# A floor taken as a maximum over pairs, and the preparations of a local attention layer placed inside the global layer before it

**Profile.** How to read it: one execution, slowest core, us unless ns; L and a number is a source line. 1 busy time by engine, 2 the same in 40 slices (tenths; PEclk the granted TensorE clock), 3 DMA queues, 4 the chain that set the end, 5 groups by cost and what they waited for, 6 DMA issues and landing times.

```text
span 1600.8 us, 44412 instructions
## 1 busy us (share of the span) xinstructions
PE 1471.2 (92%) x15904; PEld 1195.4 (75%) x15904; DVE 1360.7 (85%) x3272; ACT 1236.8 (77%) x3857; POOL 1024.7 (64%) x1012
## 2 busy tenths in 40 slices
PE   5999995899999999999699979999999999996997
PEld 3776763688888888888578858888888887874886
DVE  4787866999999999999567779999999999984776
ACT  3666662799999999999644449999999999984786
POOL 4344345788888888888321168888888888871455
PEclk9999997999999999999899979999999999997999
DMA  5000001111111122111111211211211111111132
GB/s 164 5 1 1 1 1 22 39 44 43 43 43 44 43 46 45 44 43 42 37 31 40 53 32 43 46 43 44 46 44 43 44 43 44 44 37 33 41 73 74
DMA packets 125817, 66.09 MB, mean 41 GB/s; under 512 B 89460, under 2 KB 108832, under 8 KB 125600
## 3 DMA queue, kind: packets, MB, share of 16 engines
q1 hardware_dynamic: 125600, 63.24, 17.1%
HBM read 8.92 MB, written 4.19 MB: 8 GB/s over the span
## 4 chain that ended last, share of the span: by engine, by line
PE 39%; DVE 36%; issue 16%; ACT 7%; POOL 1%; ACTq 0%; POOLq 0%; DVEq 0%
DVE wnegmax L939 10%; DVE ss L913 9%; DVE region L923 9%; PE PS L1102 7%; PE PS L1349 5%; PE PS L1104 5%; PE PS L1167 5%; ACT region L583 5%; PE PS L1103 5%; PE PS L1140 4%; PE PS L1155 2%; PE PS L1123 2%; DVE hT_lo L905 2%; DVE region L934 2%; DVE ys L957 2%
## 5 line engine op out<-in xcount | busy, mean ns | idle before, releaser
L448 POOL TENSOR_TENSOR rr<-ss,half_neg 128x16 f32<-128x16 f32 x128 | 372.7, 2912 | 173.4 <-DVE region L934 173.0
L600 ACT ACTIVATE region<-PS,wnegmax 128x128 f32<-128x128 f32 x1024 | 364.7, 383 | 15.5 <-DVE wnegmax L939 1.6
L426 POOL TENSOR_TENSOR region<-region 128x512 f32<-128x512 f32 x256 | 323.4, 1284 | 33.1 <-DVE region L923 33.1
L923 DVE TENSOR_TENSOR region<-PS,tab 128x1024 f32<-128x1024 f32 x256 | 312.1, 1219 | 30.2 <-ACT region L583 16.4
L600 ACT ACTIVATION_READ_ACCUMULATOR region<-PS,wnegmax 128x1 f32 x1024 | 228.3, 223 | 0.0
L1102 PE MATMUL PS<-w_qkv_hi,hT_hi 128*128 128x512 f32 x384 | 179.9, 468 | 26.7 <-DVE hT_lo L905 14.8
L583 ACT ACTIVATE region<-PS 128x512 f32<-128x512 f32 x256 | 154.0, 601 | 53.7 <-PE PS L1104 53.5
L950 DVE TENSOR_TENSOR region<-region,PS 128x512 f32<-128x512 f32 x256 | 175.9, 687 | 8.8
L939 DVE TENSOR_REDUCE wnegmax<-PS 128x4 f32<-128x512 f32 x256 | 173.6, 679 | 10.1 <-PE PS L1274 10.1
L1234 PE MATMUL PS<-ident,region 128*128 128x128 f32 x1024 | 156.6, 276 | 19.2 <-DVE region L950 17.4
L615 ACT ACTIVATE region<-PS 128x512 f32<-128x512 f32 x256 | 156.6, 612 | 22.2 <-PE PS L1234 22.2
(11 more groups left out here) (129 smaller groups left out, 3287.1 us busy)
## 6 DMA issues: line engine op xcount, KB each, us to landing
region<-region SPq DMA_DIRECT2D x254, 128.0 KB, 2.3
xs<-in_L_attn_x SPq DMA_DIRECT2D x8, 512.0 KB, 4.0
region<-ys SPq DMA_DIRECT2D x128, 32.0 KB, 1.7
region<-ys SPq DMA_DIRECT2D x32, 128.0 KB
out<-ys SPq DMA_DIRECT2D x16, 256.0 KB, 2.3
region<-ys SPq DMA_DIRECT2D x128, 28.0 KB, 1.8
region<-ys SPq DMA_DIRECT2D x32, 112.0 KB
region<-ys SPq DMA_DIRECT2D x128, 3.8 KB, 1.9
```

Source lines behind the costliest of these rows:

```text
L426: return pool.tensor_tensor(halves(rsum[:, s * INNER:(s + 1) * INNER]), halves(terms[:, s, 0, :]), halves(terms[:, s, 1, :])[:, :, ::-1, : ...
L448: pool.tensor_tensor(rr[:], ss[:, t % 2, :], half_neg[:], ALU.pow).then_inc(S["rr_ok"], 1)
L600: last = A(wprob[:, r, g, :], bank(3 + r, P, g * P), ACT.Exp, bias=wnegmax[:, h:h + 1], accum_out=wrowsum[:, u, 4 * r + g:4 * r + g + 1])
L923: V.tensor_tensor(terms[:, s].rearrange("p a (h d) -> p a h d", d=DH), bank(s).rearrange("p (h d) -> p h d", d=DH).unsqueeze(1).broadcast_ ...
```

**Timings so far.**

| what | value |
|---|---|
| time, median of 3 runs | 1601.89 us (1600.43 to 1602.56) |
| the profiled execution's own time | 1602.58 us |
| its span in the trace | 1600.8 us |
| TensorE (PE) busy | 1471.2 us, 92% |
| VectorE (DVE) busy | 1360.7 us, 85% |
| ScalarE (ACT) busy | 1236.8 us, 77% |
| GpSimd (POOL) busy | 1024.7 us, 64% |
| chain that ended last, by engine | PE 39%, DVE 36%, issue 16%, ACT 7%, POOL 1% |

**Computes.**

```python
x = x + _layernorm(attn_ref(_layernorm(x), W, b))        # global, causal, 1 head of 128
x = x + _layernorm(ffn_ref(_layernorm(x), ...))           # two local layers, DEPTH = 2

# one local layer; x is (8, 1024, 128)
h = shift_token(x)                                        # upper 64 channels come from the row before
q, k, v = split(h @ wqkv, 3)                              # 3 x 512, as 8 heads of 64
q = q / max(norm(q), 1e-12) * q_scale
k = k / max(norm(k), 1e-12) * k_scale
q, k = rotary_xpos(q, k)                                  # q*cos*scale + rotate_half(q)*sin*scale, ...
o = local_attention(q * 8, k, v)                          # a window of 64 sees itself and the one before
x = x + o @ wo
h = (layernorm(shift_token(x)) * lg + lb) @ w1 + b1
a, g = split(h, 2)
x = x + (a * gelu(g)) @ w2 + b2
```

**Change tried.** It has two parts. The floor of the sums of squares, an elementwise maximum with a constant, becomes a reduction by maximum over pairs of a sum and that constant. And the rotation tables, the split of the q, k and v weights and the shift, transpose and split of tile 0 are made during the last two sequences of the global layer, in parts, with the last layer norms of the global layer placed into the first two local slots. The feed-forward weights are loaded and split at other places as well, and `h_in` has another place in memory.

```diff
+        sums = sb("sums", [P, 2 * HEADS, 2])
 ...
+            load_ff_weights(0)                       # SyncE, after the loads of the constants
 ...
-                sp.wait_ge(S["stream"], 2 * l + 1)
-                load_ff_weights(l)
 ...
+                    if l and t == 2:
+                        sp.wait_ge(S["stream"], 2 * l + 1)
+                        load_ff_weights(l)
 ...
+            pool.memset(sums[:], NORM_MIN2)
 ...
-            for s in (SLOTS - 2, SLOTS - 1):
-                slot_norms(s, s % 2, min(s - 2, TILES))
+            slot_norms(SLOTS - 2, 0, SLOTS - 4)
 ...
+                    if l == 0 and t == 0:
+                        slot_norms(SLOTS - 1, 1, SLOTS - 3)
 ...
+            def first_h():                           # ScalarE, in the last tile of the global layer
+                act.wait_ge(S["xt_ps"], 1)
+                A(hT_hi[:, 0, :], bank(7, P), ACT.Copy).then_inc(S["h_hi"], 1)
 ...
-            for t in (TILES - 2, TILES - 1):
-                o_apply(t, t % TPB, t + 2)
+            o_apply(TILES - 2, TPB - 2, TILES)
 ...
+                    if l == 0 and t == -2:
+                        o_apply(TILES - 1, TPB - 1, TILES + 1)
 ...
+            def table_part(i):
+                V.tensor_tensor(tab[:, i], base[:, i], qks[:], ALU.mult).then_inc(S["tab_part"], 1)
+
+            def weights_part(i):
+                c = slice((i % 3) * INNER, (i % 3 + 1) * INNER)
+                if i < 3:
+                    V.tensor_copy(w_qkv_hi[:, c], w_qkv[:, c]).then_inc(S["w_part"], 1)
+                else:
+                    dve.wait_ge(S["w_part"], i - 2)
+                    V.tensor_tensor(w_qkv_lo[:, c], w_qkv[:, c], w_qkv_hi[:, c].bitcast(f32), ALU.subtract).then_inc(S["w_part"], 1)
+
+            def first_low():
+                dve.wait_ge(S["h_hi"], 1)
+                V.tensor_tensor(hT_lo[:, 0, :], bank(7, P), hT_hi[:, 0, :].bitcast(f32), ALU.subtract).then_inc(S["h_t"], 1)
 ...
                     slot_aggr(g, i % 2, which, g + 1)
+                    if bt == BATCH - 2:
+                        table_part(i)
+                    if bt == BATCH - 1 and i < 6:
+                        weights_part(i)
 ...
             first_attention(BATCH - 1, 1, more=False, last=True)
-
-            attention_weights_high(0)
-            dve.wait_ge(S["a_y"], 2 * TPB)
-            dve.sem_inc(S["h_go"], 1)                # now ahead of the last two sequences
+            first_low()
 ...
-            rotation_tables()
 ...
-            attention_weights_low(0)
 ...                                                  # the rest of this part is unchanged work, as
+            def last_sums():                         # residual sums and statistics of the last tiles
+            def last_norms():                        # the last three normalized tiles
 ...
-                    V.tensor_reduce(ss[:, t % 2, :], sq.rearrange("p (h d) -> p h d", d=DH), AX.X, ALU.add).then_inc(S["ss_sum"], 1)
+                    V.tensor_reduce(sums[:, :, 0], sq.rearrange("p (h d) -> p h d", d=DH), AX.X, ALU.add).then_inc(S["ss_sum"], 1)
                     dve.wait_ge(S["ss_sum"], G + 1)
-                    V.tensor_scalar(ss[:, t % 2, :], ss[:, t % 2, :], NORM_MIN2, None, ALU.max).then_inc(S["ss_ok"], 1)
+                    V.tensor_reduce(ss[:, t % 2, :], sums[:], AX.X, ALU.max).then_inc(S["ss_ok"], 1)
 ...
                         residual(t - 3)
-                    if t == 1:
+                    if l == 0 and t == -1:
+                        last_sums()
+                    if l == 0 and t == 0:
+                        last_norms()
+                    if t == 6:
                         ff_weights()
 ...
+                    if last and i == TPB - 1:        # TensorE, in the last tile of the global layer
+                        pe.wait_ge(*h_loaded(0, 0, 0))
+                        tr(bank(7, P), h_in[:, 0, :], ident[:]).then_inc(S["xt_ps"], 1)
 ...
-                pe.wait_ge(S["wa_lo"], l + 1)
+                pe.wait_ge(*((S["wa_lo"], l + 1) if l else (S["w_part"], 6)))
 ...
+                    if l == 0 and t == 0:
+                        pe.wait_ge(S["stream"], 1)
```

More of the change, by code:

```diff
@@ L117, in build_program @@
         hT_lo = sb("hT_lo", [P, 2, P], f32r)
-        h_in = part(2, DIM)
+        part(2 * DIM)
         sq = part(2 * INNER)
@@ L131, in build_program @@
         ss = sb("ss", [P, 2, 2 * HEADS])
+        sums = sb("sums", [P, 2 * HEADS, 2])
         rr = sb("rr", [P, 2 * HEADS])
         q_nrm = part(INNER)
+        h_in = part(2, DIM)
         wnegmax = sb("wnegmax", [P, HEADS])
@@ L172, in build_program @@
         turned = (5, 2)
-        names = """consts iota0 h_go w_in_ld wa_ld wf_ld x_ld zeroed n_step n_mv n_rstd ln_step ln_mv ln_rs x1_step a_xn ch_ps
+        names = """consts iota0 h_go w_in_ld tab_part w_part wa_ld wf_ld x_ld zeroed n_step n_mv n_rstd ln_step ln_mv ln_rs x1_step a_xn ch_ps
             ch_a ch_v a_sc a_nm a_exp a_pt a_pt_a a_pt_v a_pv a_o a_oap a_bcol dve_step pool_step stream h_ld0
@@ L546, in first_attention @@
                     A(pT[:, 0:n], bank(4, n), ACT.Copy).then_inc(S["a_pt_a"], 1)
+                    if last and i == TPB - 1:
+                        first_h()
                     if not last and i < 6:
@@ L632, in slot @@
                         exps(t - 1, 0)
-                    if here(t + 2):
+                    if here(t + 2) and l + t + 2:
                         h_evac(t + 2)
@@ L857, in _ @@
                 first_attention(2 * p + 1, 1)
+            dve.wait_ge(S["a_y"], 2 * TPB)
+            dve.sem_inc(S["h_go"], 1)
+            dve.wait_ge(S["consts"], 5 * DMA)
+            dve.wait_ge(S["wa_ld"], DMA * WA_LOADS)
             first_attention(BATCH - 2, 0, more=False)
             first_attention(BATCH - 1, 1, more=False, last=True)
-            attention_weights_high(0)
-            dve.wait_ge(S["a_y"], 2 * TPB)
-            dve.sem_inc(S["h_go"], 1)
+            first_low()
             T, B1 = TILES, BATCH - 1
@@ L866, in _ @@
             slot_stats(0, (T - 1, TPB - 1), None, (T - 4, B1, TPB - 4))
[L868 to L873, removed]
-            slot_aggr(T, 0, (O, Y), T + 1)
-            dve.wait_ge(S["dve_step"], 2)
@@ L876, in _ @@
-            dve.sem_inc(S["stream"], 1)
-            dve.wait_ge(S["consts"], 5 * DMA)
-            rotation_tables()
[L879 to L885, removed]
@@ L886, in _ @@
-            slot_aggr(T + 1, 1, (O, N, Y), T + 2)
-            attention_weights_low(0)
[L888 to L891, removed]
+            slot_aggr(T, 0, (O, Y), T + 1)
+            dve.wait_ge(S["w_part"], 6)
+            dve.wait_ge(S["tab_part"], TPB)
+            dve.sem_inc(S["wa_hi"], 1)
+            dve.sem_inc(S["wa_lo"], 1)
@@ new lines, in _ @@
+            dve.sem_inc(S["tab_ok"], 1)
+            def last_sums():
+                for k in (3, 2):
+                    x1_sum(B1, TPB - k, T - k)
+                dve.wait_ge(S["ln_rs"], T)
+                slot_apply(yt_(B1, TPB - 5), xt_(B1, TPB - 5), 1, Y).then_inc(S["a_y"], 1)
+                V.memset(wkT[:, :, 2 * P - WINDOW:], 0.0).then_inc(S["dve_step"], 1)
+                V.memset(wvs[WINDOW:P, 0, :], 0.0).then_inc(S["dve_step"], 1)
+                dve.wait_ge(S["dve_step"], 2)
+                dve.sem_inc(S["stream"], 1)
+                x1_sum(B1, TPB - 1, T - 1)
+                dve.wait_ge(S["ln_rs"], T + 1)
+                slot_apply(yt_(B1, TPB - 4), xt_(B1, TPB - 4), 0, Y).then_inc(S["a_y"], 1)
+                wait_then_go(S["x1_step"], T, 1)
+                for k, at in ((3, Y), (2, N), (1, O)):
+                    last = V.bn_stats(st3[:, 1, at, :], xt_(B1, TPB - k))
+                last.then_inc(S["ln_step"], 1)
+                slot_aggr(T + 1, 1, (O, N, Y), T + 2)
@@ L893, in _ @@
+            def last_norms():
+                dve.wait_ge(S["ln_rs"], T + 2)
+                for k, at in ((3, Y), (2, N), (1, O)):
+                    slot_apply(yt_(B1, TPB - k), xt_(B1, TPB - k), 1, at).then_inc(S["a_y"], 1)
+                dve.wait_ge(S["a_y"], TILES)
             for l in range(0, DEPTH):
@@ L964, in slot @@
                         rotate(t, 0)
-                    if here(t + 1):
+                    if here(t + 1) and l + t + 1:
                         h_low(t + 1)
@@ L1188, in xt @@
                     pe.wait_ge(*h_loaded(l, t, u))
+                    if G == 1:
+                        pe.wait_ge(S["a_o"], TILES)
                     if G >= 2:
```

**Effect.** Change in run time: -2.6%.

| | before | after |
|---|---|---|
| time, median of 4 runs each | 1601.49 us | 1560.49 us (1558.68 to 1561.72) |
| ratio, 95% interval | | 0.9743 (0.9726 to 0.976) |
| the profiled execution's own time | 1602.58 us | 1559.56 us |
| its span | 1600.8 us | 1557.8 us |
| one tile in the local slots | 7.89 us | 7.64 us |

The kernel became faster by 41 us, 2.6%. The last row of the table is the distance between the starts of the sums of squares of two neighbouring tiles, as a mean over 48 tiles of the first local layer.

The account below looks back on a forecast made before the run. VectorE was taken to set the pace in the local slots, with TensorE close behind. Floor 24 us plus seam 8 less 1 for the parts in the global layer gave 31 us, so 1571 us, between 1560 and 1585.

Parts of the forecast that it names:

- The mechanism of the floor: Local slots: VectorE's elementwise maximum of 16 numbers (0.43 us) is held until GpSimd's additions end; a reduction isn't held.
- The size of one such step: Local slots: the row maximum starts about 0.11 us behind the floor, not 0.34, removing 0.23 us in each of 128 tiles.
- the discount for TensorE: Local slots: of TensorE's 0.25 us idle a tile, part is handshakes that stay; 0.19 a tile counted, 24 us, not 29.
- The seam: Between global layer and first local slots: tables and weight parts leave this stretch; about 8 us kept at full pace.
- the moved feed-forward work: Feed-forward weights loaded and split at other places: nets zero.
- That tile 1 would come some 9 us earlier: At the seam: tile 1's products, which started at 270.97 us, come some 9 us earlier.
- The expectation that 1 us of this would be lost later: After the seam: of tile 1's some 9 us, about 8 us are kept at full pace.
- The cost of the parts: Global layer: parts placed there mostly fill VectorE's waits (0.54 and 0.98 us before two maxima) and cost about 1 us.
- The rival: TensorE's order already binds the slots, parts delay global maxima about 5 us, seam given back: 1607 us; slower had chance 0.02.

**Why the prediction was right, and which terms of it were too small.**

**The main cause** is the floor of the sums of squares: made as a reduction and with nothing else changed, it took 29.0 of the 41 us (1571.57 us against 1600.52). The moved preparations gave the rest: with the elementwise floor put back and all of them kept, the kernel took 1587.73 us, 12.8 us less than before.

**The mechanism of the floor was right.** The prediction said that VectorE sets the pace in the local slots, and that its elementwise maximum of 16 numbers is held until GpSimd lets go, since it ended just behind GpSimd's additions. In the kernel before, all 128 such operations started while one of the additions ran, and 125 of them ended about 0.03 us after it (median length 0.43 us). The unchanged instruction took 0.16 us when it was only placed one operation later, behind the additions, and the kernel then took 1554.82 us, 45.7 us less than before. About 0.27 us a tile of that is the hold, and 0.12 comes from the new order, in which no operation waits for the sum just ahead of it. As a reduction it takes 0.186 us beside the same additions. By the Trainium skill, "SBUF — State Buffer", section "Who interferes with whom", VectorE's `tensor_scalar` can take ports that it shares with GpSimd, and whoever comes second is blocked for the other's whole instruction, while `tensor_reduce` on this chip never contends; these traces agree, with 0.43 against 0.16 us for the first and 0.186 us for the second. Which property of the elementwise form makes it wait was not tried.

**The size of one such step was right too.** A saving of 0.23 us of VectorE's time a tile was forecast from the lengths of larger reductions. From the start of the sum to that of the row maximum VectorE took 1.59 us before and takes 1.35, and the period, the time for one tile, fell from 7.89 to 7.64 us.

**The step that failed is the discount for TensorE**, "so I count 0.19 a tile: 24 us". It took TensorE's recorded idle time, 0.25 us a tile, for all of its slack, and kept a part of that back. In truth nothing was taken back: the period fell by 0.244 us, and the term was 29 us by the times (31 by 128 times 0.244). The slack was larger than the idle time. With the elementwise floor placed later the period went down to 7.50 us, and with the floor left out altogether to 7.48 us. In these two kernels the chain of work that ended last runs through TensorE alone in the local slots, and in the kernel before and the changed one mostly through VectorE. So TensorE stood about 0.40 us below the period of the kernel before, and its busy time for a tile shrank from 7.64 to 7.45 us with the same matmuls. A busy time that shrinks with a shorter period holds waits.

**The seam was undersized**: 8 us were forecast, less 1 us for the parts in the global layer, and the moved feed-forward work was put at zero; together 7 us, measured 12.8. That tile 1 would come some 9 us earlier was nearly right, with 10.0 us, or 10.4 counted from the first row maximum of the global layer. The expectation that 1 us of this would be lost later failed. Two pairs of kernels differ by the moved work alone, with the elementwise floor in both or with the reduction in both. At tile 20 of the first local layer the sum of squares comes 12.7 us earlier in the first pair and 10.4 us in the second, and counted from each trace's first row maximum 11.6 and 11.5 us (one execution of each). So the seam itself is worth about 11.5 us by the traces, where 7 were forecast. The cost of the parts failed too: from the first row maximum of the global layer to its last it took 217.70 us before and 217.69 us after, so the parts cost nothing that shows. Nor does the difference in TensorE's clock show in the gain: between 250 and 300 us the clock was at its lower level of 1.2 GHz for 10.2 instead of 30.7 us in the first pair and for 17.1 instead of 27.3 us in the second, and the gain is the same.

That the moved feed-forward work nets zero isn't refuted. What is left of the 12.8 us beyond 11.5 lies inside their interval (10.4 to 15.0 us, from the ratio). In the second local layer, where of all the moves only that of the feed-forward loads and splits acts, the first twelve tiles took 1.4 us less with the moves in the first pair and 0.2 us more in the second. Both pairs show another 1.6 us between the last sum of squares and the end. This stretch took 171.1 to 171.7 us in the three kernels with the moves and also in the one with the floor placed later, which has none of them, and 173.2 and 173.0 us in the kernel before and the one with the reduction alone. In its first 100 us the clock was at its lower level for 13.7 us in those four and for 20.5 us in the other two. So this isn't shown to be a gain of the moves, and why the clock fell less often stays open.

**Luck.** Both terms were too small, the floor by 5 us and the seam by 5 to 6, so no error made up for another. That the time still lies inside the range is luck: it does so by half a microsecond, and two of the four executions lie below it.

**The rival**, that TensorE's own order already binds and the parts delay the global layer, up to 1607 us, is ruled out on both counts: the floor as a reduction alone took 29.0 us less, and the parts didn't delay the global layer's row maxima (217.70 and 217.69 us from the first to the last).

**What to carry to other kernels.**

When a tiny VectorE operation is far longer than its size explains, look whether it ends just behind a GpSimd operation; then move it to where GpSimd is idle, or write it in a form that isn't held. Moving it took a few lines here and gave more (45.7 us) than the other form alone (29.0 us). The move and the preparations together were not tried; if they add up as the two parts of the change did, that kernel would take about 1542 us (an estimate: 1600.5 less 45.7 and 12.8). Where TensorE is recorded as nearly always busy, don't take its idle time for its slack: compare the start-to-start distances of its groups where it waits and where it doesn't, and look through which engine the chain runs. Preparations cut into parts of 0.4 to 0.7 us can vanish in the waits of the layer before.

**What the runs showed of the hardware that was not expected.**

- The elementwise operation of 16 numbers costs VectorE next to nothing when it isn't held: the next instruction starts 0.07 us behind its start, though it is recorded as 0.16 us long. Behind the reduction of 32 numbers (0.19 us) it starts after 0.11 us.
- The matmuls' recorded busy time depends on how long TensorE is held: of 0.41 us of waiting in a tile, 0.18 us showed as idle time.
- An operation of VectorE that waits for the reduction just ahead of it starts 1.24 us behind that reduction's start (1.21 us long), and one that doesn't need its result starts after 1.13 us.
